# Two steps at a time on TensorE, with four score banks, in a recurrent layer and gated attention

## The chip, the cores and the metric

The kernel runs on one core of one Trainium2 chip. The metric is the time of the core in microseconds (us), from runs of the whole program; lower is better.

## The reference

The input x is float32, 2 batches of 2048 tokens with 256 features. A recurrent layer with a residual comes first, then attention with eight heads of 64, whose values and outputs are mixed from five experts by a top-2 choice for each token and head. What is cut here is the layer norm's code and the setup.

```python
x = x + rnn(layernorm(x))        # h = tanh(x_t Wi' + h Wh' + b), over 2048 tokens
# then x = x + attention(layernorm(x)):
q = (x @ Wq).reshape(b, t, h, dh).transpose(0, 2, 1, 3)
k = (x @ Wk).reshape(b, t, h, dh).transpose(0, 2, 1, 3)
wv = _topk_mask(gl_v, SEL) * jax.nn.sigmoid(gl_v)       # gl_v = x @ Ws, 8 heads x 5 experts
v = jnp.einsum('bthe,btek->bhtk', wv, jnp.einsum('btd,edk->btek', x, Wv))
scores = jnp.einsum('bhid,bhjd->bhij', q * scale, k)
probs = jax.nn.softmax(scores, axis=-1)
attn = jnp.einsum('bhij,bhjd->bihd', probs, v)
out = jnp.einsum('bthe,bthk,ekd->btd', _topk_mask(x @ Wd, SEL), attn, Wo)
```

## The kernel before

`prepare` does the layer norms, the recurrence and all products by token; it leaves the normed tokens, the values of each expert and the gates. The change doesn't touch it. `attend` does the attention.

Heads are taken in pairs (two heads of 64 fill 128 partitions). For a pair of heads and 512 queries there is a unit; there are 8 pairs of heads over both batches, 4 units each, 32 units in all. A unit has 16 steps, one for each 128 keys, so there are 512 steps, numbered g; u is the unit and j the step in it. In a step g TensorE does, in the order of the code: `maximum` (L959), which is a coarse score of 128 queries with 512 keys for a later unit, so that the row maxima are known before that unit begins; `shifts` (L982), which writes minus the maxima into a score bank; `scores` (L989), which adds the exact scores to it; and `product` (L1001) of the step two before, the exponentials times the values, into the bank av. The first two and the third work with 64 rows of the array for each head, the two heads side by side (64x128 tiles); the product uses 128 rows and 64 columns for each head (128x64).

PSUM has eight banks. Three of them, s_ps0 to s_ps2, take the scores in turn, one bank for a head and step. mx_ps is two banks that take one maximum of both heads. av, sum_ps and misc are one each. sum_ps holds the running sum of the first head's exponentials, which VectorE adds there (`add_low`, L868); the second head's is added by GpSimd in SBUF. misc takes everything else, one thing after the other: projections of later queries and keys (L943, two for each unit), the turned maxima (L967), the sums (L1010), the sums turned to columns (L1016), the outputs turned to rows (L1023), and for the output rows their turning (L1044) and their projection (L1060). A list MISC holds the order of these uses, and `misc_free` makes each wait for the reader of the one before.

The other engines: ScalarE turns scores into exponentials (`probs`, L1135), five steps of which are kept, and copies from misc. VectorE reduces each maximum (L843), which frees mx_ps, adds to sum_ps, inverts the sums (`inverse`), weighs the rows with them (`weigh_rows`, L880), and adds the residual to an output row (`finish`, L891). GpSimd adds up the second head's exponentials (L814), mixes values and outputs. Each engine has its own order, written out by a loop over g; semaphores connect them. There is no scheduler. After the last step a tail follows, in which eight of the 32 blocks of output rows (128 tokens each) are turned and projected.

## Time and profile before

| | |
|---|---|
| median of 3 runs | 1868.93 us (1868.32 to 1869.97) |
| the profiled execution | 1870.13 us, its span 1868.2 us |
| TensorE (PE) busy | 1758.0 us, 94% |
| GpSimd (POOL) | 1301.9 us, 70% |
| VectorE (DVE) | 1095.2 us, 59% |
| ScalarE (ACT) | 780.3 us, 42% |
| mean granted TensorE clock | 0.974 of full speed |
| chain that ended last | PE 81%, DVE 4%, issue 3% |

The attention loop runs from about 281 us to 1830 us of the span. In the profile, PE is TensorE's matmuls, and their ends are modelled: a matmul may be shown as still busy when its successor has begun, so the distance between two starts says more than a duration. Groups of the same line are merged in a timeline, and "x4" says how many instructions stand in a row; one float32 matmul is two such instructions. The number in brackets is how long the engine was idle before, and who ended that.

### The profile page before, as it was taken

To read this page: it belongs to the slowest core of one execution; us is meant where nothing else is said; L and a number is where in the kernel's file an instruction comes from. 1 tells how busy PE (TensorE), PEld (TensorE's weight loads), DVE (VectorE), ACT (ScalarE), POOL (GpSimd) and SP (SyncE) were. 2 spreads that over 40 slices of the span, in tenths; PEclk is the share of its full clock that TensorE was granted. 3 is DMA by queue.
4 is the path that set the end of the run, shared out by engine and by line. 5 is a ranking of instruction groups with operands and counts; after the bars stand their busy time and mean duration, and the time that the engine had idled before them with its cause. 6 is when DMAs were issued, how large, how long until landed. Compare 5 with 4: busy or idle time off the path is not lost.

```text
span 1868.2 us, 24529 instructions
## 1 busy us (share of the span) xinstructions
PE 1758.0 (94%) x8281; PEld 725.4 (39%) x8281; DVE 1095.2 (59%) x1530; ACT 780.3 (42%) x1581; POOL 1301.9 (70%) x1088
## 2 busy tenths in 40 slices
PE   6968569999999999999999999999999999999997
PEld 6964223333333333333333333333333333333333
DVE  7038646666666666666666665656565556666621
ACT  2323214444444444444444444444444444444442
POOL 1015286777788888888888887776787778876663
PEclk9978879999999999999999999999999999999997
DMA  2003631111111111111111121112111111000002
GB/s 110 0 24 124 187 120 37 43 37 37 38 43 37 37 37 43 38 38 37 36 51 52 51 70 38 55 56 61 35 49 56 49 47 50 1 1 1 15 20 51
DMA packets 64120, 89.30 MB, mean 48 GB/s; under 512 B 5312, under 2 KB 45312, under 8 KB 63488
## 3 DMA queue, kind: packets, MB, share of 16 engines
q1 hardware_dynamic: 64000, 87.79, 15.1%
q8 instruction: 64, 1.05, 0.2%
q14 instruction: 56, 0.46, 0.1%
HBM read 67.32 MB, written 20.45 MB: 47 GB/s over the span
## 4 chain that ended last, share of the span: by engine, by line
PE 81%; DVE 4%; issue 3%; POOL 0%; DMA 0%; ACT 0%; DVEq 0%; SPq 0%; ACTq 0%
PE av L1001 26%; PE s_ps L989 22%; PE mx_ps L959 12%; PE s_ps L982 6%; PE misc L943 6%; PE misc L1060 2%; PE misc L1010 1%; DVE sum_ps L868 1%; DVE tops L843 1%; PE misc L967 1%; PE misc L1016 1%; PE misc L1023 1%; DVE o_rows L880 1%; PE mx_ps L1060 1%; PE misc L1044 1%
## 5 line engine op out<-in xcount | busy, mean ns | idle before, releaser
L843 DVE TENSOR_REDUCE tops<-mx_ps 128x2 f32<-128x1024 f32 x512 | 627.0, 1225 | 594.0 <-PE mx_ps L959 593.7
L1135 ACT ACTIVATE probs<-s_ps 128x512 f32<-128x512 f32 x1024 | 555.8, 595 | 683.8 <-PE s_ps L989 683.8
L814 POOL TENSOR_TENSOR sum_hi<-sum_hi,probs 128x512 f32<-128x512 f32 x448 | 570.7, 1274 | 262.9 <-ACT probs L1135 261.7
L1001 PE MATMUL av<-probs,v_sb 128*64 128x512 f32 x2048 | 552.1, 618 | 0.0
L989 PE MATMUL s_ps<-q_s,k_s 64*128 64x512 f32 x2048 | 533.3, 590 | 0.0
L868 DVE TENSOR_TENSOR sum_ps<-probs,sum_ps 128x512 f32<-128x512 f32 x448 | 307.5, 686 | 31.3 <-ACT probs L1135 31.1
L959 PE MATMUL mx_ps<-k_hi,q_hi 64*128 64x512 f32 x1024 | 266.3, 503 | 20.1 <-DVE tops L843 20.1
L1001 PEld LDWEIGHTS av<-probs,v_sb 128*64 128x64 f32 x2048 | 101.3, 134 | 387.6 <-issue 387.6
L959 PEld LDWEIGHTS mx_ps<-k_hi,q_hi 64*128 64x128 f32 x1024 | 99.4, 184 | 342.0 <-DVE tops L843 252.8
L989 PEld LDWEIGHTS s_ps<-q_s,k_s 64*128 64x128 f32 x2048 | 198.9, 185 | 44.5
L982 PE MATMUL s_ps<-shift_t,pick 64*128 64x512 f32 x1024 | 214.8, 398 | 0.0
L787 POOL TENSOR_TENSOR mixed_o<-o_rows,gates 128x640 f32<-128x640 f32 x128 | 158.6, 1262 | 10.0 <-DVE o_rows L880 9.9
L757 POOL TENSOR_TENSOR mixed_v<-xv_c,gates 128x640 f32<-128x640 f32 x128 | 158.4, 1259 | 10.2 <-DMA xv_c<-xv_dram 9.0
L199 POOL TENSOR_SCALAR xn<-x_sb,sm 128x256 f32<-128x256 f32 x32 | 42.9, 1354 | 148.8 <-DVEq L290 148.8
L943 PE MATMUL misc<-xc,w_pair 128*128 128x512 f32 x228 | 112.4, 615 | 15.6 <-DVE o_rows L880 13.7
L982 PEld LDWEIGHTS s_ps<-shift_t,pick 64*128 64x128 f32 x1024 | 101.2, 186 | 7.8 <-ACT probs L1135 5.7
L814 POOL TENSOR_TENSOR sum_hi<-probs 128x512 f32<-128x512 f32 x32 | 40.7, 1272 | 81.6 <-ACT probs L1135 81.6
L764 POOL TENSOR_TENSOR mixed_v<-mixed_v 128x512 f32<-128x512 f32 x64 | 81.5, 1273 | 6.1 <-ACT probs L1135 2.6
L799 POOL TENSOR_TENSOR acc<-acc,mixed_o 128x640 f32<-128x640 f32 x48 | 74.5, 1552 | 0.2
L794 POOL TENSOR_TENSOR acc<-acc,mixed_o 128x640 f32<-128x640 f32 x48 | 74.4, 1550 | 0.2
L943 PEld LDWEIGHTS misc<-xc,w_pair 128*128 128x128 f32 x228 | 38.8, 190 | 91.5 <-issue 91.5
L435 ACT ACTIVATE h_t<-z,bias 128x128 f32 (+1 forms) x96 | 30.1, 363 | 59.4 <-PE z L330 57.5
(125 smaller groups left out, 1224.6 us busy)
## 6 DMA issues: line engine op xcount, KB each, us to landing
xc<-x2t_dram SPq DMA_DIRECT2D x60, 512.0 KB, 4.2
xv_c<-xv_dram SPq DMA_DIRECT2D x64, 320.0 KB, 4.3
xv_dram<-tok_sb SPq DMA_DIRECT2D x32, 160.0 KB, 1.8
x_sb<-x SPq DMA_DIRECT2D x4, 1024.0 KB, 7.8
x_dram<-x_sb SPq DMA_DIRECT2D x8, 512.0 KB, 5.5
x2t_dram<-xn_t SPq DMA_DIRECT2D x8, 512.0 KB, 3.3
x<-x_dram SPq DMA_DIRECT2D x32, 128.0 KB, 3.8
out<-y SPq DMA_DIRECT2D x64, 64.0 KB, 2.1
```

The source lines that it names most:

```text
L757: linked(e.tensor_tensor(mixed_v[:, j], xv_c[t % 3][:, j].unsqueeze(1).to_broadcast([P, 2, E, DH]), gates[:, j0 + j, p % PAIRS * 2:p % PAI ...
L764: linked(e.tensor_tensor(m[:, :, 0:4:2, :], m[:, :, 0:4:2, :], m[:, :, 1:4:2, :], ALU.add), v_link, v_links)
L787: linked(e.tensor_tensor(mixed_o[:, j], o_rows[:, 2 * batch + j].unsqueeze(2).to_broadcast([P, 2, E, DH]), gates[:, j0 + j, H + 2 * hp:H + ...
L814: e.tensor_tensor(a, a0, x, ALU.add).then_inc(hi_added, 1)
L843: v.tensor_reduce(tops[:, u % 2, i, c, :], mx_ps[:], AX.X, ALU.max).then_inc(mx_free, 1)
L868: v.tensor_tensor(sum_ps[:], x, former, ALU.add).then_inc(lo_added, 1)
L943: ins = mm(bank_of(key), w_pair[p % 2][:, k, 0 if what == "k" else 1, :], tokens[:, k, :], start=(k == 0), stop=(k == DC - 1))
L959: ins = mm(mx_ps[:, h, :], q_hi[u % SLOTS][HALVES[h], i * P:(i + 1) * P], k_hi[p % 2][HALVES[h], c * CH:(c + 1) * CH], start=True, stop=True)
L982: mm(s_ps[n % 3][:], pick[HALVES[h], :], shift_t[u % 2][HALVES[h], :], start=True, stop=False)
L989: mm(s_ps[n % 3][:], k_s[p % 2][HALVES[h], j * P:(j + 1) * P], q_s[u % SLOTS][HALVES[h], :], start=False, stop=True).then_inc(s_full, 1)
L1001: ins = mm(av[HALVES[h], :], v_sb[p % 2][:, j, h, :], probs[g % PBUF][:, h, :], start=(j == 0), stop=(j == UNIT - 1))
L1135: a(probs[g % PBUF][:, h, :], s_ps[n % 3][:], ACT.Exp, scale=SCALE).then_inc(exp_done, 1)
```

## The change

TensorE's loop takes two steps at a time (a pair, or BLOCK): maximum, shifts and scores of the first, the same of the second, then the two products of the pair before. A fourth score bank takes misc's place. A pair of steps uses two banks for its first step and the other two for its second (`pair_of`), in turned order in the next pair. What used misc is listed in BESIDE by pairs, at most two things each, stands after the pair's products, and writes the banks of the pair's first step, whose exponentials are read by then. mx_ps, av and sum_ps stay as they are; the first head's sum was in PSUM before and stays there.

ScalarE, VectorE and GpSimd follow in pairs: the other engines' work on what stands beside a pair is done at the start of the next pair. ScalarE copies the turned rows (`rows_over`), and VectorE multiplies the output gates by the inverse sums (chosen, 128x40) instead of weighing the rows. Six steps of probs are kept instead of five. The first projections use s_ps3 and av for q 1 and q 2. Turned output rows stand at other steps, three for each of the last two units instead of four, so ten blocks of rows are left for the tail, in which the last unit's sums and rows are now turned ahead of the projections.

```diff
-LAG_AV = 2
+BLOCK = 2
 LEAD = 20
-PBUF = 5
+PBUF = 6
...
+    if u in (NU - 2, NU - 1) and j in (0, 6, 10):
+        return JT + 3 * (u - NU + 2) + (0, 6, 10).index(j)
     return None
+
+
+def projected_in(g):
+
+    return turned_in(g - BLOCK) if g >= BLOCK else None
...
-IN_TAIL = 2 * JT - 2 * NCH
-
-MISC = ["maxima 0"]
-for _g in range(STEPS):
+IN_TAIL = JT + 6
...
+    if _u and _j == 2:
+        _what.append(("sums", _u - 1))
+    if _u and _j == 4:
+        _what += [("columns", _u - 1), ("rows", _u - 1)]
+    if _j == 12 and _u < NU - 1:
+        _what.append(("shift", _u + 1))
+    if turned_in(_g) is not None:
+        _what.append(("turned", turned_in(_g)))
+    if projected_in(_g) is not None:
+        _what.append(("projected", projected_in(_g)))
+    BESIDE[_g] = _what
+
+
+def pair_of(g):
+
+    n, second = divmod(g, BLOCK)
+    return (n + second) % 2
...
+        def beside(what, of):
+
+            g = next(g for g in BESIDE if (what, of) in BESIDE[g])
+            return s_ps[2 * pair_of(g) + BESIDE[g].index((what, of))]
 
         def bank_of(key):
-            return FIRST_BANK.get(key, misc[:])
+            return FIRST_BANK[key] if key in FIRST else beside("projection", PROJECTIONS[key])[:]
+
+        def shift_bank(u):
+            return beside("shift", u) if u else sum_ps
...
                 def inverse(u):
+                    p, c = divmod(u, NCH)
+                    b, hp = divmod(p, PAIRS)
                     eng.wait_ge(sums_turned, u + 1)
-                    v.reciprocal(inv[:], misc[:].rearrange("p (i h n) -> p i h n", i=4, h=2)[:, :, :, 0]
-                                 ).then_inc(inv_ready, 1)
-
-                def weigh_rows(u):
-                    eng.wait_ge(o_turned, u + 1)
-                    eng.wait_ge(inv_ready, u + 1)
+                    v.reciprocal(inv[:], columns_bank(u)[:].rearrange("p (i h n) -> p i h n", i=4, h=2)[:, :, :, 0]
+                                 ).then_inc(inv_known, 1)
+                    eng.wait_ge(inv_known, u + 1)
                     if u:
                         eng.wait_ge(o_mixed, 2 * u)
-                    v.tensor_tensor(o_rows[:].rearrange("p i h d -> p (i h) d"),
-                                    misc[:].rearrange("p (n d) -> p n d", d=DH),
-                                    inv[:].rearrange("p i h -> p (i h)").unsqueeze(2).to_broadcast([P, 8, DH]), ALU.mult
-                                    ).then_inc(o_ready, 1)
+                    v.tensor_tensor(chosen[:], gates[:, b * JT + 4 * c:b * JT + 4 * c + 4, H + 2 * hp:H + 2 * hp + 2, :],
+                                    inv[:].unsqueeze(3).to_broadcast([P, 4, 2, E]), ALU.mult).then_inc(inv_ready, 1)
...
                 for m in range(UNIT):
                     maximum(m)
-                for g in range(STEPS + 2):
+                for g in range(0, STEPS + BLOCK, BLOCK):
                     u, j = divmod(g, UNIT)
-                    if g < STEPS:
-                        for m in maxima_in(g):
+                    if g and projected_in(g - BLOCK) is not None:
+                        finish(projected_in(g - BLOCK))
+                    if j == 6 and u:
+                        inverse(u - 1)
+                    for step in range(g, min(g + BLOCK, STEPS)):
+                        for m in maxima_in(step):
                             maximum(m)
-                    if 1 <= g <= STEPS:
-                        add_low(g - 1)
-                    if j == 5 and u and g < STEPS:
-                        inverse(u - 1)
-                    if j == 7 and u and g < STEPS:
-                        weigh_rows(u - 1)
-                    if g >= 2 and rows_in(g - 2) is not None:
-                        finish(rows_in(g - 2))
+                    for step in range(max(g - BLOCK, 0), g):
+                        add_low(step)
...
+                def first_read(g, n):
+
+                    pe.wait_ge(exp_done, 2 * g + n + 1)
+
+                def beside_read(what, of):
+
+                    if what == "projection":
+                        pe.wait_ge(kept, of + 1)
+                    elif what == "sums":
+                        pe.wait_ge(sums_kept, of + 1)
...
+                    n, second = divmod(g, BLOCK)
                     for h in range(2):
-                        n = 2 * g + h
-                        if n >= 3:
-                            pe.wait_ge(exp_done, n - 2)
-                        mm(s_ps[n % 3][:], pick[HALVES[h], :], shift_t[u % 2][HALVES[h], :], start=True, stop=False)
+                        if second:
+                            others = BESIDE[g - 1 - BLOCK] if n else ()
+                            if h < len(others):
+                                beside_read(*others[h])
+                            elif n:
+                                pe.wait_ge(exp_done, 2 * (g - 1 - BLOCK) + h + 1)
+                        elif n:
+                            pe.wait_ge(exp_done, 2 * (g - 1) + h + 1)
+                        mm(s_ps[2 * pair_of(g) + h][:], pick[HALVES[h], :], shift_t[u % 2][HALVES[h], :],
+                           start=True, stop=False)
...
+                for g in range(0, STEPS, BLOCK):
+                    for step in (g, g + 1):
+                        for m in maxima_in(step):
+                            maximum(m)
+                        shifts(step)
+                        scores(step)
+                    if g:
+                        product(g - 2)
+                        product(g - 1)
+                    for n, (what, of) in enumerate(BESIDE[g]):
+                        first_read(g, n)
+                        if what == "projection":
+                            project(list(PROJECTIONS)[of])
+                        elif what == "sums":
+                            sum_up(of)
...
+                product(STEPS - 2)
+                product(STEPS - 1)
                 sum_up(NU - 1)
+                for f in range(IN_TAIL, IN_TAIL + 2):
+                    turn_acc(f)
                 turn_sums(NU - 1)
-                project_rows(IN_TAIL)
-                project_rows(IN_TAIL + 1)
                 turn_rows(NU - 1)
-                for f in range(IN_TAIL + 2, IN_TAIL + 4):
-                    turn_acc(f)
+                for f in range(IN_TAIL, IN_TAIL + 2):
                     project_rows(f)
...
+                def rows_over(u):
+                    act.wait_ge(o_turned, u + 1)
+                    if u:
+                        act.wait_ge(o_mixed, 2 * u)
+                    a(o_rows[:].rearrange("p i h d -> p (i h d)"), rows_bank(u)[:], ACT.Copy).then_inc(o_ready, 1)
...
-                for g in range(STEPS + 2):
+                for g in range(0, STEPS + BLOCK, BLOCK):
                     u, j = divmod(g, UNIT)
-                    if g >= 1 and projection_in(g - 1):
-                        keep(projection_in(g - 1))
-                    if j == 1 and u:
+                    if u and j == 2:
                         sums_over(u - 1)
-                    if j == 2 and u:
                         outputs_over(u - 1)
-                    if j == 4 and u and g < STEPS:
-                        keep_sums(u - 1)
-                    if j == 14 and u < NU - 1:
-                        shift_over(u + 1)
-                    if g >= 1 and rows_in(g - 1) is not None:
-                        turned_over(rows_in(g - 1))
-                    for h in range(2 if g < STEPS else 0):
-                        exponential(g, h)
+                    for what, of in BESIDE[g - BLOCK] if g else ():
+                        if what == "projection":
+                            keep(list(PROJECTIONS)[of])
+                        elif what == "sums":
+                            keep_sums(of)
```

TensorE, steps 12 and 13 of a unit, before. mx_ps is the maximum, s_ps the shifts (from shift_t) and the scores (from q_s), av the product.

```order
L959 MATMUL mx_ps<-k_hi0,q_hi1 128x512 x2
L982 MATMUL s_ps0<-shift_t1,pick 128x512
L982 MATMUL s_ps1<-shift_t1,pick 128x512
L989 MATMUL s_ps0<-q_s3,k_s1 128x512
L989 MATMUL s_ps1<-q_s3,k_s1 128x512
L1001 MATMUL av<-probs0,v_sb1 64x512 x2
L959 MATMUL mx_ps<-k_hi0,q_hi1 128x512 x2
L982 MATMUL s_ps2<-shift_t1,pick 128x512
L982 MATMUL s_ps0<-shift_t1,pick 128x512
L989 MATMUL s_ps2<-q_s3,k_s1 128x512
L989 MATMUL s_ps0<-q_s3,k_s1 128x512
L1001 MATMUL av<-probs1,v_sb1 64x512 x2
```

The same two steps on TensorE, now:

```order
L988 MATMUL mx_ps<-k_hi0,q_hi1 128x512 x2
L1017 MATMUL s_ps0<-shift_t1,pick 128x512
L1017 MATMUL s_ps1<-shift_t1,pick 128x512
L1024 MATMUL s_ps0<-q_s3,k_s1 128x512
L1024 MATMUL s_ps1<-q_s3,k_s1 128x512
L988 MATMUL mx_ps<-k_hi0,q_hi1 128x512 x2
L1017 MATMUL s_ps2<-shift_t1,pick 128x512
L1017 MATMUL s_ps3<-shift_t1,pick 128x512
L1024 MATMUL s_ps2<-q_s3,k_s1 128x512
L1024 MATMUL s_ps3<-q_s3,k_s1 128x512
L1036 MATMUL av<-probs4,v_sb1 64x512 x2
L1036 MATMUL av<-probs5,v_sb1 64x512 x2
```

The first product has moved from between the two maxima to behind the second scores.

VectorE where a block of output rows is finished (y), before. tops is the reduction of a maximum.

```order
L868 TENSOR_TENSOR sum_ps<-probs,sum_ps 128x512
L843 TENSOR_REDUCE tops<-mx_ps 128x2
L868 TENSOR_TENSOR sum_ps<-probs,sum_ps 128x512
L891 TENSOR_TENSOR y<-misc,x_0 128x256
L843 TENSOR_REDUCE tops<-mx_ps 128x2
```

VectorE at the like place, now:

```order
L878 TENSOR_REDUCE tops<-mx_ps 128x2 x2
L885 TENSOR_REDUCE shift<-tops 128x8
L903 TENSOR_TENSOR sum_ps<-probs,sum_ps 128x512 x2
L922 TENSOR_TENSOR y<-s_ps,x_0 128x256
L878 TENSOR_REDUCE tops<-mx_ps 128x2 x2
L903 TENSOR_TENSOR sum_ps<-probs,sum_ps 128x512 x2
```

Two reductions now stand in a row with both additions behind them, and y stands directly ahead of a pair's reductions.

## Rows read from the trace of the kernel before

**Rows 1.** The page's first section: busy us, share, instructions of each engine

```profile
PE 1758.0 (94%) x8281; PEld 725.4 (39%) x8281; DVE 1095.2 (59%) x1530; ACT 780.3 (42%) x1581; POOL 1301.9 (70%) x1088
```

**Rows 2.** The page's costliest groups: busy, mean ns, idle before, who ended it

```profile
L943 PE MATMUL misc<-xc,w_pair 128*128 128x512 f32 x228 | 112.4, 615 | 15.6 <-DVE o_rows L880 13.7
```

**Rows 3.** Timeline of one ordinary step: start us, us, engine, line, op

```profile
452.61 0.50 PE L959 MATMUL mx_ps<-k_hi,q_hi 64*128 64x512 f32 x2
...
452.95 0.40 PE L982 MATMUL s_ps<-shift_t,pick 64*128 64x512 f32 x2
...
453.16 1.23 DVE L843 TENSOR_REDUCE tops<-mx_ps 128x2 f32<-128x1024 f32 x1 [0.71 <-PE mx_ps L959]
453.19 1.02 PE L989 MATMUL s_ps<-q_s,k_s 64*128 64x512 f32 x4
...
454.14 1.08 PE L1001 MATMUL av<-probs,v_sb 128*64 128x512 f32 x4
454.24 1.09 ACT L1135 ACTIVATE probs<-s_ps 128x512 f32<-128x512 f32 x2 [1.45 <-PE s_ps L989]
454.30 0.69 DVE L868 TENSOR_TENSOR sum_ps<-probs,sum_ps 128x512 f32<-128x512 f32 x1
...
455.15 0.50 PE L959 MATMUL mx_ps<-k_hi,q_hi 64*128 64x512 f32 x2
```

**Rows 4.** Timeline at the loop's start, where a step has no product yet

```profile
283.13 0.50 PE L959 MATMUL mx_ps<-k_hi,q_hi 64*128 64x512 f32 x2
...
283.67 1.23 DVE L843 TENSOR_REDUCE tops<-mx_ps 128x2 f32<-128x1024 f32 x1 [3.64 <-PE mx_ps L959]
283.70 1.03 PE L989 MATMUL s_ps<-q_s,k_s 64*128 64x512 f32 x4
...
284.95 0.50 PE L959 MATMUL mx_ps<-k_hi,q_hi 64*128 64x512 f32 x2 [0.22 <-DVE tops L843]
```

**Rows 5.** Timeline of TensorE where the sums follow a product

```profile
434.46 1.08 PE L1001 MATMUL av<-probs,v_sb 128*64 128x512 f32 x4
...
435.37 0.59 PE L1010 MATMUL misc<-sum_lo,ones 128*64 128x512 f32 x1
...
436.33 0.50 PE L959 MATMUL mx_ps<-k_hi,q_hi 64*128 64x512 f32 x2
```

**Rows 6.** Timeline of TensorE in a late step without a maximum

```profile
1821.88 0.51 PE L982 MATMUL s_ps<-shift_t,pick 64*128 64x512 f32 x2
...
1824.18 0.50 PE L982 MATMUL s_ps<-shift_t,pick 64*128 64x512 f32 x2
```

**Rows 7.** Timeline where output rows are turned, projected and finished in the loop

```profile
1278.21 0.55 PE L1044 MATMUL misc<-ident,acc_in 128*128 128x128 f32 x3
...
1281.21 1.54 PE L1060 MATMUL misc<-wo_sb,acc_t 128*128 128x256 f32 x5
...
1282.60 0.38 PE L1060 MATMUL misc<-wo_sb,acc_t 64*128 64x256 f32 x1
...
1283.25 1.23 DVE L843 TENSOR_REDUCE tops<-mx_ps 128x2 f32<-128x1024 f32 x1 [1.89 <-PE mx_ps L959]
...
1284.98 0.42 DVE L891 TENSOR_TENSOR y<-misc,x 128x256 f32<-128x256 f32 x1
```

**Rows 8.** Timeline of TensorE in the tail, projections of output rows

```profile
1840.89 1.73 PE L1060 MATMUL mx_ps<-wo_sb,acc_t 128*128 128x256 f32 x6 [0.72 <-ACT acc_t L1167]
...
1843.82 1.73 PE L1060 MATMUL mx_ps<-wo_sb,acc_t 128*128 128x256 f32 x6 [0.72 <-ACT acc_t L1167]
...
1856.48 3.20 PE L1060 MATMUL mx_ps<-wo_sb,acc_t 128*128 128x256 f32 x6 [0.72 <-ACT acc_t L1167]
...
1861.23 3.19 PE L1060 MATMUL mx_ps<-wo_sb,acc_t 128*128 128x256 f32 x6 [0.72 <-ACT acc_t L1167]
```

**Rows 9.** Windows of the tail: PE, PEld, DVE, ACT, POOL busy, then granted clock

```profile
1844.00:1848.00 4.00, 2.43 (x11) 1.38 (x11) 0.42 (x1) 0.54 (x2) 3.78 (x4) 1.00 0.37 92
1848.00:1852.00 4.00, 3.28 (x10) 1.58 (x9) 0.42 (x1) 0.54 (x2) 3.84 (x3) 0.55 0.19 49
```

More of the change, by code:

```diff
@@ L528 @@
 STEP_OF = {projection_in(_g): _g for _g in range(STEPS) if projection_in(_g)}
-IN_TAIL = 2 * JT - 2 * NCH
-MISC = ["maxima 0"]
-for _g in range(STEPS):
+IN_TAIL = JT + 6
+BESIDE = {}
+for _g in range(0, STEPS, BLOCK):
     _u, _j = divmod(_g, UNIT)
+    _what = []
     if projection_in(_g):
-        MISC.append(projection_in(_g))
-    if _j == 3 and _u:
-        MISC.append(f"sums {_u - 1}")
-    if _j == 4 and _u:
-        MISC.append(f"columns {_u - 1}")
-    if _j == 6 and _u:
-        MISC.append(f"rows {_u - 1}")
-    if _j == 13 and _u < NU - 1:
-        MISC.append(f"maxima {_u + 1}")
-    if rows_in(_g) is not None:
-        MISC.append(("turned", rows_in(_g)))
-    if _g and rows_in(_g - 1) is not None:
-        MISC.append(("projected", rows_in(_g - 1)))
-MISC += [f"sums {NU - 1}", f"columns {NU - 1}", f"rows {NU - 1}"]
+        _what.append(("projection", PROJECTIONS[projection_in(_g)]))
+    if _u and _j == 2:
[12 more added lines that the diff above has]
+    return (n + second) % 2
 def summed(g):
@@ L596, in attend @@
         wo_sb = sb("wo_sb", [P, 3, D])
-        s_ps = [psum(f"s_ps{n}", [P, CH]) for n in range(3)]
+        s_ps = [psum(f"s_ps{n}", [P, CH]) for n in range(4)]
         mx_ps = psum("mx_ps", [P, 2, CH])
         av = psum("av", [P, CH])
-        misc = psum("misc", [P, CH])
         sum_ps = psum("sum_ps", [P, CH])
@@ L696, in _ @@
                     load_tokens(key)
-                for g in range(STEPS + LAG_AV + 1):
+                for g in range(STEPS + 4):
                     p, s = divmod(g, PAIR)
@@ L1005, in sum_up @@
                 def sum_up(u):
-                    misc_free(f"sums {u}")
                     pe.wait_ge(lo_out, u + 1)
@@ L1047, in project_rows @@
                 def project_rows(f):
-                    if tail_rows(f):
-                        if f >= IN_TAIL + 2:
-                            pe.wait_ge(y_ready, f - 1)
-                        bank = mx_ps[:, f % 2, 0:D]
-                    else:
-                        misc_free(("projected", f))
-                        bank = misc[:, 0:D]
+                    if tail_rows(f) and f >= IN_TAIL + 2:
+                        pe.wait_ge(y_ready, f - 1)
+                    bank = projected_bank(f)
                     if f == 0:
@@ L1078, in _ @@
                 turn_shift(0)
-                for g in range(STEPS):
-                    u, j = divmod(g, UNIT)
-                    for m in maxima_in(g):
-                        maximum(m)
-                    shifts(g)
-                    scores(g)
-                    if g >= LAG_AV:
-                        product(g - LAG_AV)
-                    if j == 3 and u:
-                        sum_up(u - 1)
-                    if projection_in(g):
-                        project(projection_in(g))
-                    if j == 4 and u:
-                        turn_sums(u - 1)
-                    if j == 6 and u:
-                        turn_rows(u - 1)
-                    if j == 13 and u < NU - 1:
-                        turn_shift(u + 1)
-                    if rows_in(g) is not None:
-                        turn_acc(rows_in(g))
-                    if g and rows_in(g - 1) is not None:
-                        project_rows(rows_in(g - 1))
@@ L1101, in _ @@
-                for g in range(STEPS - LAG_AV, STEPS):
-                    product(g)
-                turn_acc(IN_TAIL)
-                turn_acc(IN_TAIL + 1)
+                for g in range(0, STEPS, BLOCK):
[13 more added lines that the diff above has]
+                            sum_up(of)
+                        elif what == "columns":
+                            turn_sums(of)
+                        elif what == "rows":
+                            turn_rows(of)
+                        elif what == "shift":
+                            turn_shift(of)
+                        elif what == "turned":
+                            turn_acc(of)
+                        elif what == "projected":
+                            project_rows(of)
@@ L1164, in turned_over @@
                         act.wait_ge(rows_done, f - 1)
-                    bank = s_ps[f % 3] if tail_rows(f) else misc
+                    bank = turned_bank(f)
                     a(acc_t[f % 2][:, 0:2, :], bank[:, 0:2 * P].rearrange("p (c n) -> p c n", c=2), ACT.Copy)
```

149 lines of the change are left out of this document (78 added, 71 removed).

## The prediction, made before the changed kernel was run

> **What bounds the kernel now.** I read the page's first line first [rows 1]: TensorE is busy for 94% of the span, every other engine for 70% or less. Then the timeline of one ordinary step in the attention loop [rows 3], since 512 such steps make up most of the span. A step has four groups on TensorE: a maximum (mx_ps), the shifts and the scores of two heads (both s_ps), and the product with the values (av). From one maximum to the next are 455.15 - 452.61 = 2.54 us, and from the maximum to the product 454.14 - 452.61 = 1.53 us, which leaves 1.01 us from the product to the next maximum. No group waits for another engine. VectorE's reduction of a maximum starts at 453.16, which is 0.55 us after the maximum, and takes 1.23 us, so mx_ps is free at 1.78 us into the step. The next maximum comes at 2.54, so 0.76 us are spare. ScalarE ends its two exponentials 2.72 us into the step, also with room, since the bank that the next step needs first was read long before. So the loop is bound by TensorE's own order of work, and by what may follow what.
>
> Two waits of other work matter. The projections into misc leave TensorE idle for 15.6 us in all, mostly until VectorE has read the rows out of the one bank misc [rows 2]. And TensorE changes the form of its groups: maximum, shift and score run as 64x128 tiles, the product as 128x64 tiles. What such a change costs can be read where a product is followed by the summing matmul of the same form [rows 5]: 435.37 - 434.46 = 0.91 us, against 1.01 to a maximum. So a change costs about 0.10 us.
>
> The rule that speaks for this edit is of the Trainium skill, TensorEngine Tiling (Array Packing), Key Properties: changing the tiling mode drains the engine. By that rule, two of the four changes in every two steps go, 256 x 2 x 0.10 = 51 us less. The trace agrees on the 0.10 us.
>
> **The change: the pair of steps.** The new order in a pair is maximum, shifts, scores, maximum, shifts, scores, product, product, and then what stands beside it. It removes two changes of form. But it also takes the product away that stood between two maxima. There is still one mx_ps, and every maximum waits for the reduction of the last one. The very sequence occurs once before, at the loop's start, where no product runs yet [rows 4]: a maximum at 283.13, scores at 283.70, the next maximum not before 284.95, and this is 1.82 us after the first. The reduction started at 283.67 and took 1.23, so it ended at 284.90, and 0.05 us later TensorE went on. Scores to their successor of the same form last 0.95 - 0.10 = 0.85 us (the 0.95 is 454.14 - 453.19 [rows 3]), so TensorE would be ready at 283.70 + 0.85 = 284.55: it stands for 0.4 us. This is the wait that takes the place of the drain.
>
> A pair then costs: 1.82 from first to second maximum; 1.53 from there to the first product; and two products and the way to the next maximum. For the last, product, sum and maximum [rows 5] is the same sequence, as the sum has the product's size and form: 436.33 - 434.46 = 1.87. The sum is 5.22 us, against 2 x 2.54 = 5.08. The difference of 0.14 is small between terms that are read to 0.01 each; from finer reading of the same groups I take 0.136 and keep 0.11 to 0.16. Queued behind the waiting maximum are the second shifts, scores and both products, so all of it moves. Maxima stand in the first 492 steps, 246 pairs: 246 x 0.136 = +33.5 us (27 to 39).
>
> The last 10 pairs have no maximum and no such wait. A step there lasts 1824.18 - 1821.88 = 2.30 us [rows 6], and a pair saves two changes of form plus some of the weight load that one hides: 0.20 to 0.50, I take 0.36, so 10 x -0.36 = -3.6 us.
>
> **The other edits.** (a) misc goes. What used it now writes the bank of a pair's first step, whose exponentials ended long before the products do. So the 15.6 us go: -16 us (0 to -18). What is late next is the second shift of the next pair, which waits for that bank's reader. A projection is read by two ScalarE passes (two passes last 1.09 [rows 3]); they begin about 0.1 us after the next pair, and end at 1.2, while the second shift comes at 1.82 + 0.34 = 2.16. Cover 0.9 us, and the exponentials, due at 1.63, aren't late either. (b) Turning the sums and the rows now stand in one place, with one change of form less in 31 units: -3 us (0 to -6). (c) The weighing of o_rows moves: ScalarE copies the rows, one pass of 0.55, VectorE multiplies 128x40 gates by the inverse sums instead of 128x512 rows. The small product is not in the trace; it costs more than nothing and less than the 128x256 addition's 0.42 [rows 7]. It comes before the pair's reductions, but its input is there before the pair begins, and the reduction isn't due before 0.55. Hidden, cost 0 (0 to +3). (d) VectorE adds the output rows (y) now ahead of the pair's reductions, not behind an addition. The last piece of a row's projection runs beside the next maximum, 1282.60 + 0.38 = 1282.98. With y's 0.42 behind it the reduction can start about 1283.45, not 1283.25 [rows 7]: 0.2 us in 18 pairs, and as the reduction is now what TensorE waits for, +3.6 us (0 to +5). (e) VectorE's two additions of a pair (0.69 each) follow the second reduction, which ends at 1.82 + 0.55 + 1.23 = 3.6; they end at 5.0, before the next reduction is due at 5.22 + 0.55. (f) GpSimd keeps its work, 70% busy over the span [rows 1], and pairs get longer; a sixth buffer of probs gives it and VectorE one step more. Nothing. SyncE's loads are issued one step later, two projections ahead of use. Nothing.
>
> (g) Two of the output rows move from the loop to the tail, where ten stand now instead of eight. In the loop a row costs about 0.5 for turning (its group lasts 0.55) and 1.49 for projecting (a reduction stands 0.55 behind its maximum; 1283.25 - 0.55 - 1281.21) [rows 7], so -2 x 2.0 = -4 us. In the tail a row lasts 1843.82 - 1840.89 = 2.93 us at a granted clock of 2.4 GHz, and 1861.23 - 1856.48 = 4.75 at 1.2 GHz; the clock fell after some 8 us of this loosely filled stretch [rows 8, 9]. Two rows more are 5.9 if at full clock. Turning unit 31's rows now goes ahead of two projections, so that GpSimd's mixing is ready earlier and the later rows don't wait for it (under 1 us). I take +5 (if the clock holds, -2; if both rows are slow, +9).
>
> **Sum.** +33.5 - 3.6 - 16 - 3 + 3.6 - 4 + 5 = +15.5 us. The profiled execution took 1870.1 us (span 1868.2 and 1.9 around it), 1.2 above the median 1868.9. So 1870.1 + 15.5 = 1885.6 in its terms and 1884 as a median, 0.8% slower. What this measurement can tell from no change is about 0.2%, 3.7 us.
>
> **Rivals.** First, faster by the changes of form: the second maximum doesn't wait, and in each of 256 pairs two changes go, 0.10 each. That is -51 in place of +33.5 - 3.6, so about 1870 - 51 - 16 - 3 + 4 - 4 + 5 = 1805, median 1804. It is also what the Trainium skill's drain rule, cited above, says if nothing takes the drain's place. Against it are the 1.82 us of [rows 4]: one reduction of 1.23 would have to be 0.4 shorter. 4%.
>
> Second, the pair costs no more than before (5.08), because a maximum that comes while TensorE stands idle runs quicker, or two products in a row save more than the sum's 1.87 says. Then 33.5 goes, and it is 1870 - 3.6 - 16 - 3 + 4 - 4 + 5 = 1852, median 1851. For it: misc's 15.6 us are sure to be seen. Against it: the four differences come from a trace in which the same groups repeat to 0.01 us. 8%.
>
> Third, a wash: the pair costs 5.15, 0.07 more, and so 17 us; with the rest 1869, median 1868. The cost of a pair alone decides between these cases: from 5.15 on the kernel isn't faster. 13%.
>
> Fourth, slower still: ahead of the second shift a reader of the borrowed bank is late (ScalarE has up to four passes to do at the start of a unit's second pair, and an addition of VectorE before them), or the longer idle time lowers the granted clock in places. 0.3 us in each of the 8 x 32 pairs would be 77 us; 0.3 in two pairs of a unit 19 us, which gives 1903. I see cover of 0.9 us in the rows, so 12%.
>
> **How the numbers follow.** Forecast 63%, its own range 1876 to 1893 from the bounds of the pair (-7/+6), of (a) and of the tail (-7/+4). For 8 in 10 the range goes down through most of the wash and up toward the fourth case: 1867 to 1897. Faster by over 0.2%: 4 + 8 = 12%. Within: 13%. Slower: 63 + 12 = 75%.
>
> **What would show it.** In the changed kernel's timeline: second maximum 1.82 us after the first, and TensorE idle before it for about 0.4 us (less what the modelled ends of matmuls hide), released by the reduction; pairs 5.22 us apart; in the table of waits "mx_ps, waited for tops" rises by far, and the projections' wait is gone; VectorE's share falls a little, ScalarE's rises by 32 passes. Ten rows in the tail. A pair of 4.9 us or less, or a second maximum 1.5 us after the first, makes the forecast wrong; waits at the second shift speak for the fourth case.

## The result, and the profile after

The changed kernel takes 1876.09 us (median of 6 runs, 1874.32 to 1876.84), the one before 1868.70 in the same comparison (6 runs, 1867.55 to 1871.72). The ratio is 1.0036, with a 95% interval of 1.0023 to 1.0049: slower by 7.4 us at the medians. The forecast was 1884 us, slower by 15. The direction and the range held (at the edge of the forecast's own 1876 to 1893), but less than half of the forecast difference came. The two profiled executions are 1870.13 and 1875.50 us, 5.4 apart; the sums below are in their terms.

The page of the changed kernel: busy times, the chain that ended last by engine and by line, and four of the costliest groups (busy us, mean ns, then idle before and who ended it).

```profile
PE 1714.7 (92%) x8281; PEld 746.2 (40%) x8281; DVE 1126.1 (60%) x1530; ACT 801.9 (43%) x1613; POOL 1299.1 (69%) x1088
...
PE 67%; DVE 19%; issue 1%; DMA 0%; ACT 0%; SPq 0%; ACTq 0%; DVEq 0%
...
L1024 PE MATMUL s_ps<-q_s,k_s 64*128 64x512 f32 x2048 | 533.6, 590 | 0.0
L1036 PE MATMUL av<-probs,v_sb 128*64 128x512 f32 x2048 | 495.7, 605 | 0.0
L988 PE MATMUL mx_ps<-k_hi,q_hi 64*128 64x512 f32 x1024 | 266.9, 504 | 84.8 <-DVE tops L878 84.8
...
L972 PE MATMUL s_ps<-xc,w_pair 128*128 128x512 f32 x240 | 120.4, 624 | 0.0
```

Beside [rows 1], TensorE is busy 43 us less in a kernel that takes longer. The chain went through VectorE for 4% of the span before and for 19% now. The idle time ahead of the maxima is 84.8 us, released by the reduction (tops); it was 20.1. The projections (L972) wait for nothing, where [rows 2] had 15.6. ScalarE has the 32 passes more that were forecast (1613 against 1581 instructions); VectorE's share, forecast to fall a little, rose from 59% to 60%.

One pair on TensorE, in the changed kernel's timeline (start us, us, engine, line, op):

```profile
705.49 0.50 PE L988 MATMUL mx_ps<-k_hi,q_hi 64*128 64x512 f32 x2
705.83 0.40 PE L1017 MATMUL s_ps<-shift_t,pick 64*128 64x512 f32 x2
706.06 1.02 PE L1024 MATMUL s_ps<-q_s,k_s 64*128 64x512 f32 x4
707.31 0.50 PE L988 MATMUL mx_ps<-k_hi,q_hi 64*128 64x512 f32 x2 [0.23 <-DVE tops L878]
707.65 0.39 PE L1017 MATMUL s_ps<-shift_t,pick 64*128 64x512 f32 x2
707.88 1.02 PE L1024 MATMUL s_ps<-q_s,k_s 64*128 64x512 f32 x4
708.83 1.94 PE L1036 MATMUL av<-probs,v_sb 128*64 128x512 f32 x8
710.70 0.50 PE L988 MATMUL mx_ps<-k_hi,q_hi 64*128 64x512 f32 x2
```

Here is the forecast's pair: the second maximum 707.31 - 705.49 = 1.82 us after the first, held by the reduction; the products 1.52 after that; the next pair 1.87 after the products; 5.21 in all. The bracket shows only 0.23 of the wait, since the ends of matmuls are modelled: the scores are drawn as 1.02 long, though behind 707.88 their successor starts after 0.95.

So the pair is as forecast, and the rest of the sum has to hold the difference. I divide the span by ScalarE's exponentials, whose starts mark the units in every kernel (us from the span's start, and lengths worked out from them):

| kernel | first exponential | units 0 to 29 | units 30 and 31 | last exponential to end |
|---|---|---|---|---|
| before | 280.93 | 1454.04 | 93.38 | 39.89 |
| after | 276.56 | 1474.09 | 86.45 | 36.52 |
| difference | -4.37 | +20.05 | -6.93 | -3.37 |

The four differences add up to +5.4. Most of the first lies in `prepare`, which the change does not touch: the first matmul of `attend` starts at 227.90 us instead of 231.85, which is 3.95 of the 4.37. In the changed kernel and the runs below that share its code up to there, the first exponential came at 276.0 to 281.1 us, so this difference tells nothing of the change. What it would be in a mean of executions isn't known; the other three columns repeat to about 0.4 us between kernels that share the code in question.

### The profile page after: what moved, and what is told of

It reads as the page before. It is cut to its first block, busy times and chain, and to the rows that moved or that the text cites. A ratio compares the mean times of both kernels' runs of the same rounds, so it can differ in the third digit from the quotient of the medians.

```text
span 1873.6 us, 24597 instructions
## 1 busy us (share of the span) xinstructions
PE 1714.7 (92%) x8281; PEld 746.2 (40%) x8281; DVE 1126.1 (60%) x1530; ACT 801.9 (43%) x1613; POOL 1299.1 (69%) x1088
## 4 chain that ended last, share of the span: by engine, by line
PE 67%; DVE 19%; issue 1%; DMA 0%; ACT 0%; SPq 0%; ACTq 0%; DVEq 0%
PE av L1036 26%; DVE tops L878 17%; PE s_ps L1024 12%; PE mx_ps L988 12%; PE s_ps L972 6%; PE s_ps L1017 3%; PE s_ps L1086 2%; PE s_ps L1044 1%; DVE chosen L914 1%; PE s_ps L1050 1%; PE s_ps L996 1%; PE mx_ps L1086 1%; PE s_ps L1074 1%; DVE y L922 0%; PE mx_ps L972 0%
## 5 line engine op out<-in xcount | busy, mean ns | idle before, releaser
L1036 PE MATMUL av<-probs,v_sb 128*64 128x512 f32 x2048 | 495.7, 605 | 0.0
L988 PE MATMUL mx_ps<-k_hi,q_hi 64*128 64x512 f32 x1024 | 266.9, 504 | 84.8 <-DVE tops L878 84.8
L1036 PEld LDWEIGHTS av<-probs,v_sb 128*64 128x64 f32 x2048 | 124.3, 136 | 340.1 <-ACT probs L1160 181.5
L823 POOL TENSOR_TENSOR mixed_o<-o_rows,chosen 128x640 f32<-128x640 f32 x128 | 158.6, 1261 | 11.7 <-ACT o_rows L1190 9.3
L972 PE MATMUL s_ps<-xc,w_pair 128*128 128x512 f32 x240 | 120.4, 624 | 0.0
L972 PEld LDWEIGHTS s_ps<-xc,w_pair 128*128 128x128 f32 x240 | 41.2, 191 | 76.6 <-ACT probs L1160 46.2
L806 POOL TENSOR_TENSOR v_sb<-mixed_v 128x256 f32<-128x256 f32 x64 | 46.6, 729 | 19.4 <-PE av L1036 13.5
```

The source lines that it names most:

```text
L823: linked(e.tensor_tensor(mixed_o[:, j], o_rows[:, 2 * batch + j].unsqueeze(2).to_broadcast([P, 2, E, DH]), chosen[:, 2 * batch + j].unsque ...
L972: ins = mm(bank_of(key), w_pair[p % 2][:, k, 0 if what == "k" else 1, :], tokens[:, k, :], start=(k == 0), stop=(k == DC - 1))
L988: ins = mm(mx_ps[:, h, :], q_hi[u % SLOTS][HALVES[h], i * P:(i + 1) * P], k_hi[p % 2][HALVES[h], c * CH:(c + 1) * CH], start=True, stop=True)
L1036: ins = mm(av[HALVES[h], :], v_sb[p % 2][:, j, h, :], probs[g % PBUF][:, h, :], start=(j == 0), stop=(j == UNIT - 1))
```

## The experiments

The first theory was that the pair costs more because the second maximum waits for VectorE's reduction; its rival, that pairing costs in another way, by the order itself or by the borrowed banks. On the tail, theory C was that the clock fell in the kernel before because TensorE waited for GpSimd's mixing; its rival E, that the order of the tail's first instructions decides whether it holds.

### The second maximum later

The products stay together, but the pair's second maximum stands behind the second scores, which gives the reduction time (from the fifth pair on).

```diff
+                    late = list(maxima_in(g + 1)) if g >= 8 else []
                     for step in (g, g + 1):
                         for m in maxima_in(step):
-                            maximum(m)
+                            if m not in late:
+                                maximum(m)
                         shifts(step)
                         scores(step)
+                    for m in late:
+                        maximum(m)
```

> The changed kernel, but the pair's second maximum stands behind the second scores (shifts, scores, shifts, scores between the two maxima). Theory W (the wait of the second maximum for the reduction ate the gain): maxima are then 2.5 and 2.3 us apart, both over 1.82, no wait is left, a pair falls from 5.21 to 4.7 to 4.85 us, and 246 pairs give -90 to -120 us: 1756 to 1786 us. Rival V (the order of forms matters little; another engine holds the pair at about the old length, VectorE with its two reductions and two additions in a row, or ScalarE): 1840 us or more.

Measured: 1750.22 us, ratio 0.9379 [0.9366, 0.9393] to the kernel before (1866.45 in this comparison). Its pair:

```profile
703.41 0.50 PE L988 MATMUL mx_ps<-k_hi,q_hi 64*128 64x512 f32 x2
703.75 0.39 PE L1017 MATMUL s_ps<-shift_t,pick 64*128 64x512 f32 x2
703.99 1.02 PE L1024 MATMUL s_ps<-q_s,k_s 64*128 64x512 f32 x4
704.44 0.80 PE L1017 MATMUL s_ps<-shift_t,pick 64*128 64x512 f32 x2
705.08 1.02 PE L1024 MATMUL s_ps<-q_s,k_s 64*128 64x512 f32 x4
705.53 0.80 PE L988 MATMUL mx_ps<-k_hi,q_hi 64*128 64x512 f32 x2
706.26 1.94 PE L1036 MATMUL av<-probs,v_sb 128*64 128x512 f32 x8
708.13 0.50 PE L988 MATMUL mx_ps<-k_hi,q_hi 64*128 64x512 f32 x2
```

The maxima are 2.12 and 2.60 us apart (I expected 2.5 and 2.3), no bracket is left, and the pair takes 708.13 - 703.41 = 4.72 instead of 5.21. The instructions are the same, so the theory of the wait holds: it costs 0.49 us a pair, and without it two steps together are 0.36 cheaper than twice 2.54. Units 0 to 29 take 1348.22 us, 106 less than before. The time is 6 us below the range that I expected.

### The products apart

Each product again stands behind its step's scores; all other edits stay.

```diff
                         shifts(step)
                         scores(step)
-                    if g:
-                        product(g - 2)
-                        product(g - 1)
+                        if g:
+                            product(step - 2)
```

> The changed kernel, but each step's product follows its own scores again, as in the kernel before; banks, what stands beside a pair and the other engines stay in pairs. Theory W: no maximum waits, a pair takes 2 x 2.54 = 5.08 us, 0.13 less than now, 246 pairs: -32 us, 1844 us, so that the rest of the change alone is 25 us faster than the kernel before. Rival (the pair's cost is in the waits for borrowed banks, not in the maximum): 1870 us or more.

Measured: 1834.81 us, 0.9828 [0.9814, 0.9842]. TensorE has the step of before, now from 702.41 to 704.95:

```profile
702.41 0.50 PE L988 MATMUL mx_ps<-k_hi,q_hi 64*128 64x512 f32 x2
702.75 0.40 PE L1017 MATMUL s_ps<-shift_t,pick 64*128 64x512 f32 x2
702.99 1.02 PE L1024 MATMUL s_ps<-q_s,k_s 64*128 64x512 f32 x4
703.94 1.08 PE L1036 MATMUL av<-probs,v_sb 128*64 128x512 f32 x4
704.95 0.50 PE L988 MATMUL mx_ps<-k_hi,q_hi 64*128 64x512 f32 x2
```

So the rest of the change alone is a gain, borrowed banks included, and standing products together with the wait takes back 1876.1 - 1834.8 = 41 us. Units 0 to 29 take 1430.36, 23.7 less than before, where the terms (a) and (b) gave about 18; the time is 9 us below the 1844 that I expected.

### Half the reduction

The reduction reads the first 256 of each 512 columns, so the maxima are those of half the keys; all other work is the same.

```diff
-                    v.tensor_reduce(tops[:, u % 2, i, c, :], mx_ps[:], AX.X, ALU.max).then_inc(mx_free, 1)
+                    v.tensor_reduce(tops[:, u % 2, i, c, :], mx_ps[:, :, 0:CH // 2], AX.X, ALU.max).then_inc(mx_free, 1)
```

> The changed kernel, but VectorE's reduction of a maximum reads only the first 256 of each 512 columns, so that it lasts about 0.6 us less; the maxima are then taken over half of the keys. Theory W: mx_ps is free before the first scores are through, the second maximum comes 1.44 instead of 1.82 us after the first, a pair takes 4.72 to 4.85 us: -88 to -120 us, 1756 to 1788 us. Rival (TensorE needs the time itself): within 10 us of 1876.

Measured: 1740.35 us, 0.9329 [0.9314, 0.9343]. The order of TensorE is the changed kernel's, and yet the pair is 695.50 - 690.78 = 4.72:

```profile
690.78 0.50 PE L988 MATMUL mx_ps<-k_hi,q_hi 64*128 64x512 f32 x2
...
692.07 0.54 PE L988 MATMUL mx_ps<-k_hi,q_hi 64*128 64x512 f32 x2
...
695.50 0.50 PE L988 MATMUL mx_ps<-k_hi,q_hi 64*128 64x512 f32 x2
```

The second maximum comes 1.29 us after the first (I expected 1.44), so TensorE had been held for 1.82 - 1.29 = 0.53. The time is 16 us below the expected range. Units 0 to 29 take 1348.38, as with the late maximum to 0.2 us. Of the 10 us between the two medians the profiled executions show 6.3 ahead of the loop, where the many first reductions are shorter too (first exponential at 269.94 against 276.23). Two quite different edits that let mx_ps be free in time give the same loop, so the wait for the reduction is what the pair cost, and not the order. The borrowed banks are the same in both edits; that they cost nothing is shown by the products apart, and between 290 and 1600 us TensorE has no idle time ahead of a borrowed bank in either of them or in the changed kernel.

### The tail's order alone, in the kernel before

The last unit's sums and rows are turned ahead of the two first projections, and VectorE weighs the rows ahead of finishing two blocks; two blocks of output rows more, as in the changed kernel, are not in it. Shown is TensorE's part of the edit.

```diff
+                sum_up(NU - 1)
                 turn_acc(IN_TAIL)
                 turn_acc(IN_TAIL + 1)
-                sum_up(NU - 1)
                 turn_sums(NU - 1)
+                turn_rows(NU - 1)
                 project_rows(IN_TAIL)
                 project_rows(IN_TAIL + 1)
-                turn_rows(NU - 1)
```

> The kernel before with the changed kernel's order in the tail: sums first, the last unit's rows turned ahead of the two first projections; eight rows stay in the tail. Theory C (in the kernel before the waits for GpSimd's mixing thinned TensorE's work in the tail until its clock fell; without them it holds): the four last rows take 2.93 instead of 4.75 us, -7 us, and 1 us of waits goes: 1860 to 1862 us. Rival D (the clock falls after some 8 us of this thin stretch whatever waits there are, and in the changed kernel it held for another reason): -1 us, 1867 to 1868 us.

Measured: 1859.34 us, 0.9962 [0.995, 0.9974]; from the last exponential to the end 32.34 us instead of 39.89. In the kernel before, the timeline of GpSimd and TensorE in the tail has this:

```profile
1835.39 0.66 PE L1016 MATMUL misc<-ident,sums_t 128*128 128x128 f32 x4 [0.70 <-ACT sums_t L1153]
...
1840.65 2.47 POOL L787 TENSOR_TENSOR mixed_o<-o_rows,gates 128x640 f32<-128x640 f32 x2 [9.88 <-DVE o_rows L880]
...
1844.81 1.53 POOL L799 TENSOR_TENSOR acc<-acc,mixed_o 128x640 f32<-128x640 f32 x1
...
1846.40 0.55 PE L1044 MATMUL s_ps<-ident,acc 128*128 128x128 f32 x3 [0.85 <-POOL acc L799]
```

In the middle of the tail TensorE waited for GpSimd's sum (acc) of one block, and behind that wait the windows of [rows 9] go from full clock to half. The window ahead of them:

```profile
1840.00:1844.00 4.00, 2.56 (x12) 1.47 (x11) 1.00 (x2) 1.08 (x4) 3.27 (x3) 1.00 0.41 107
```

With the new order the mixing starts at 1834.15, that wait is gone, and the granted clock (the column behind the five engines) stays:

```profile
1840.00:1844.00 4.00, 2.64 (x11) 1.69 (x12) 0.42 (x1) 1.03 (x4) 3.92 (x3) 1.00 0.29 73
1844.00:1848.00 4.00, 3.28 (x15) 1.78 (x13) 0.42 (x1) 0.54 (x2) 1.62 (x2) 1.00 0.41 97
1848.00:1852.00 4.00, 2.90 (x13) 1.53 (x12) 0.85 (x2) 0.89 (x4) 0.00 (x0) 1.00 0.36 98
```

The new order also takes away the 0.70 us for which TensorE waited for ScalarE's copy of the sums at 1835.39; a wait of 0.30 for the inverse sums comes in its place.

### The tail's old order, in the changed kernel

```diff
                 turn_sums(NU - 1)
-                turn_rows(NU - 1)
                 for f in range(IN_TAIL, IN_TAIL + 2):
                     project_rows(f)
+                turn_rows(NU - 1)
```

> The changed kernel, but in the tail the last unit's rows are turned behind the two first projections again, as in the kernel before. Theory C (the clock fell before because rows 28 to 31 had to wait for GpSimd's mixing and so thinned TensorE's work): here four rows stand between, the mixing is 3.3 us later but still in time, no wait arises, and the clock holds: within 2 us of the changed kernel, 1874 to 1878 us. Rival E (the place of the turning in itself decides whether the clock holds): the clock falls, five or more rows take 4.75 instead of 2.93 us, +8 to +13 us, 1884 to 1889 us.

Measured: 1877.54 us, 1.0056 [1.0041, 1.0071], against 1.0036 for the changed kernel; the tail lasts 36.62 us, as with the new order (36.52), and the projections of its last eight rows stand 2.92 to 2.93 apart. The mixing begins 3 us later beside the tail's start, but six rows now stand ahead of the last unit's four, where four stood before, and TensorE waits for GpSimd nowhere:

```profile
1850.21 2.48 POOL L823 TENSOR_TENSOR mixed_o<-o_rows,chosen 128x640 f32<-128x640 f32 x2 [7.50 <-ACT o_rows L1190]
...
1852.36 0.55 PE L1074 MATMUL s_ps<-ident,acc 128*128 128x128 f32 x3
1852.76 1.54 POOL L829 TENSOR_TENSOR acc<-acc,mixed_o 128x640 f32<-128x640 f32 x1
...
1855.28 0.55 PE L1074 MATMUL s_ps<-ident,acc 128*128 128x128 f32 x3
```

So it isn't the place of the turning as such (E falls). C is borne out: where TensorE didn't wait for the mixing, in all three kernels whose windows I read (this one, the one above and the changed kernel), the clock stayed at 2.4 GHz. It isn't isolated, though: none of the three has the 0.70 us wait for the sums either, and none of these kernels has one of the two waits without the other. How thin the work must be for a fall isn't shown.

### The small product behind the reductions

The timeline of the changed kernel at the third pair of a unit, where the gates are multiplied by the inverse sums (chosen):

```profile
826.06 0.21 DVE L909 RECIPROCAL inv<-s_ps 128x8 f32<-128x8 f32 x1 [0.92 <-PE s_ps L1050]
826.24 1.28 POOL L849 TENSOR_TENSOR sum_hi<-sum_hi,probs 128x512 f32<-128x512 f32 x1
826.30 1.28 DVE L914 TENSOR_TENSOR chosen<-gates,inv 128x40 f32<-128x40 f32 x1
826.39 0.19 PEld L988 LDWEIGHTS mx_ps<-k_hi,q_hi 64*128 64x128 f32 x2 [0.17 <-issue]
826.39 0.50 PE L988 MATMUL mx_ps<-k_hi,q_hi 64*128 64x512 f32 x2
...
827.50 1.21 DVE L878 TENSOR_REDUCE tops<-mx_ps 128x2 f32<-128x1024 f32 x1
...
828.77 0.50 PE L988 MATMUL mx_ps<-k_hi,q_hi 64*128 64x512 f32 x2 [0.80 <-DVE tops L878]
```

40 elements in a partition take 1.28 us, the product ends 0.06 after GpSimd's addition beside it, and the reduction starts 0.56 us late (827.50, not 826.39 + 0.55 = 826.94). The second maximum comes 2.38 us after the first instead of 1.82. The theory was that this product is held by GpSimd and costs the difference of the units from the forecast; the rival, that it is hidden, as I had it. The edit takes the product out of `inverse` into a function of its own, `choose` (its code is left out here), and puts it behind both reductions of the pair, with the same operands; nothing else is changed.

```diff
                 for step in range(g, min(g + BLOCK, STEPS)):
                     for m in maxima_in(step):
                         maximum(m)
+                if j == 6 and u:
+                    choose(u - 1)
                 for step in range(max(g - BLOCK, 0), g):
                     add_low(step)
```

> The changed kernel, but the small product chosen stands behind the pair's two reductions on VectorE. In the changed kernel it lasts 0.20 to 1.28 us, and always ends 0.06 us after the GpSimd instruction that was running when it began; the pair at steps 6 and 7 of a unit then has its second maximum 2.0 to 2.3 us after the first. Theory P (it is held by GpSimd's instruction, and holds back the reduction and so the second maximum): the interval is 1.82 again in all units, -6 to -8 us, 1868 to 1870 us, unless GpSimd, whose mixing gets its gates some 3 us later, is late elsewhere. Rival (these intervals have another cause): no change, 1874 to 1878 us.

Measured: 1869.96 us (12 runs), 1.0013 [1.0004, 1.0021]. The 95% interval lies below the changed kernel's. The second maximum at steps 6 and 7 comes 1.82 us after the first in each of the units 1 to 29, where it came after 1.82 to 2.38 in the changed kernel. Units 0 to 29 take 1467.35 us, 6.7 less.

### The inverse sums in PSUM

That the product ends with GpSimd's instruction may be for its operands, which are both in SBUF (P1), or because any instruction of VectorE is slow at this place (P2). The reciprocals now go beside the sums in their PSUM bank, and the product, in its old place ahead of the reductions, reads one operand from SBUF and one from PSUM.

```diff
-                    v.reciprocal(inv[:], columns_bank(u)[:].rearrange("p (i h n) -> p i h n", i=4, h=2)[:, :, :, 0]
-                                 ).then_inc(inv_known, 1)
+                    cols = columns_bank(u)[:].rearrange("p (i h n) -> p i h n", i=4, h=2)
+                    v.reciprocal(cols[:, :, :, 1], cols[:, :, :, 0]).then_inc(inv_known, 1)
...
-                                    inv[:].unsqueeze(3).to_broadcast([P, 4, 2, E]), ALU.mult).then_inc(inv_ready, 1)
+                                    cols[:, :, :, 1:2].to_broadcast([P, 4, 2, E]), ALU.mult).then_inc(inv_ready, 1)
...
                     elif what == "columns":
-                        pe.wait_ge(inv_known, of + 1)
+                        pe.wait_ge(inv_ready, of + 1)
```

The last lines are TensorE's: the bank is free only when the product has read it.

> The changed kernel, but the inverse sums are written beside the sums in their PSUM bank, so that chosen reads the gates from SBUF and the inverses from PSUM instead of both from SBUF. Theory P1 (an operation of VectorE whose both inputs and output are in SBUF is held while a GpSimd instruction runs, one with an input in PSUM is not): chosen lasts 0.2 to 0.3 us in all 32 units, and the time is as with chosen out of the way, 1868 to 1870 us. Rival P2 (held whatever its operands' place): 0.2 to 1.28 us as now, 1874 to 1878 us.

Measured: 1870.32 us (12 runs), 1.0016 [1.0007, 1.0024]. One line each of the same view, all 32 instances by duration (least, median, largest, in ns); first the changed kernel:

```profile
L914 DVE TENSOR_TENSOR chosen<-gates,inv x32: 199/911/1278, 343.7 to 1843.1; 128x40 f32<-128x40 f32 x32
```

Then with one operand in PSUM:

```profile
L914 DVE TENSOR_TENSOR chosen<-gates,s_ps x32: 195/196/197, 346.0 to 1837.9; 128x40 f32<-128x40 f32 x32
```

The product takes 0.196 us every time, beside the same GpSimd work (at 825.25 an addition of 1.28 us runs, and the product takes 0.20 from 825.49). P1 holds. Units 0 to 29 take 1466.57 us, 7.5 less than in the changed kernel.

The Trainium skill, SBUF — State Buffer, Who interferes with whom, has the rule: a VectorE instruction with two inputs in SBUF contends with a GpSimd instruction that reads SBUF; the ports that they share are an exclusive lock, and the order of issue decides which of the two is blocked; with at most one input in SBUF, outside the 2-port modes, the VectorE instruction doesn't contend. The traces agree, with 0.199 to 1.278 us against 0.195 to 0.197. Of its two sides no run here shows the other, GpSimd held by VectorE.

### The late maximum and PSUM together

Both edits of the late maximum and of the inverse sums in PSUM, to see if their gains add up.

> The pair's second maximum behind the second scores, and the inverse sums in PSUM as in the run beside it. Theory W: without a wait of TensorE for the reductions a longer or shorter chosen is hidden, so it is no faster than the late maximum alone (1750 us): 1747 to 1751 us. Rival (chosen or VectorE still delays something in that version): 1740 to 1745 us.

Measured: 1748.15 us (5 runs), 0.9361 [0.9348, 0.9375]. Units 0 to 29 take 1347.80 us, against 1348.22 with the late maximum alone: where no maximum waits for the reduction, a slow product ahead of it costs nothing, and the gains don't add. This version and the late maximum alone can't be told apart; both are well below both kernels.

## Why the prediction was right in direction and wrong in size

The stages and the runs price each term. For units 0 to 29, "other edits" is the run with products apart minus before, "the pair" is the run with the inverse in PSUM minus that, and "chosen" the changed kernel minus this.

| term | forecast | measured |
|---|---|---|
| pair, and y ahead of reductions (d), units 0 to 29 | 240 x 0.136 + 16 x 0.2 = +35.8 | 1466.57 - 1430.36 = +36.2 |
| misc's idle time and columns with rows, units 0 to 29 | -18 | 1430.36 - 1454.04 = -23.7 |
| chosen (c) | 0 (0 to +3) | 1474.09 - 1466.57 = +7.5 |
| units 30 and 31 | about -7.4 | -6.9 |
| tail (g) | +5 | -3.4 |
| ahead of the loop | 0 | -4.4, of which 3.95 in unchanged code |
| sum | +15.4 | +5.3 |

(The fourth row is 6 x 0.136 + 2 x 0.2 for the pairs with maxima and rows left, -3.6 for the last ten pairs, -4 for two rows, and -1 for misc.)

**The pair: right.** [Rows 4], [rows 3] and [rows 5], of a place without products, of an ordinary step and of sums behind a product, gave 1.82, 1.53 and 1.87. Measured are 1.82, 1.52 and 1.87, and the sum over 240 pairs is right to 0.4 us. Only the time for which TensorE stands was read too short, 0.4 against 0.53. That the wait is the cause, and takes 0.49 us a pair, is shown by the late maximum and by half the reduction.

**The tail: wrong, the largest miss, 8.4 us.** The step that failed is the +5 in (g): I read "the clock fell after some 8 us of this loosely filled stretch" from [rows 8, 9] and carried the fall over to a tail with other waits. All ten rows ran at the full clock in the changed kernel:

```profile
1852.00:1856.00 4.00, 3.01 (x14) 1.53 (x12) 0.85 (x2) 0.78 (x3) 3.41 (x3) 1.00 0.37 99
1856.00:1860.00 4.00, 2.83 (x12) 1.86 (x13) 0.42 (x1) 0.84 (x4) 0.00 (x0) 1.00 0.27 76
1860.00:1864.00 4.00, 3.28 (x15) 1.66 (x13) 0.42 (x1) 0.54 (x2) 0.00 (x0) 1.00 0.40 93
1864.00:1868.00 4.00, 2.71 (x13) 1.49 (x12) 0.85 (x2) 1.07 (x4) 0.00 (x0) 1.00 0.38 97
```

The same term had "if the clock holds, -2", which is near the -3.4. What I had at hand and passed over is TensorE's wait for GpSimd at 1846.40; I priced it at "under 1 us" as a wait, and not by a fall of the clock behind it. The run of the kernel before with only the tail's order changed gives that price: the tail is 39.89 - 32.34 = 7.5 us shorter, of which the waits themselves are 0.70 + 0.85 - 0.30 = 1.25.

**The small product: wrong, 7.5 us with bounds of 0 to 3.** The step was "it costs more than nothing and less than the 128x256 addition's 0.42". That addition reads one operand from PSUM; the new product reads both from SBUF, and none of the rows I weighed had that. By size the bound was sound (0.196 to 0.20 us when not held), by operands it was not. And "hidden" held only up to a duration of 0.64 us: it starts 0.09 ahead of the maximum, whose reduction is due 0.55 behind it. The median was 0.911.

**The other edits: undervalued by some 6 us.** Turning columns and rows in one place gives 0.15 us a unit (0.49 and 0.53 to the maximum, against twice 0.585), -4.6 in place of -3. The 15.6 us of idle time are gone. In seven of the eight units with output rows in the loop the run with products apart gains 1.11 to 1.17 us, in most others 0.75; I have not located the further 0.4. The y's of (d) cost about 0.11 us in each such pair, 0.2 forecast: a unit with two of them loses 1.39 us between products apart and the inverse in PSUM, one without 1.17, which is 0.146 for each of its eight pairs.

**The gain of the first rival was priced too low.** It took two changes of form at 0.10, 0.20 us a pair, and with the rest 1804. The unstalled pair is 0.36 below, as I had myself taken for the last ten pairs, where a pair has no maximum. The chance of 4% was no error: with this order the reduction takes it all. But the same step hid what the change was worth one line further on: 1750 us, if the second maximum stands behind the second scores. The drain rule of the Trainium skill, TensorEngine Tiling (Array Packing), Key Properties, thus speaks in the right direction, and the trace gives 5.08 - 4.72 = 0.36 us for two changes with all that goes with them.

The errors had both signs (-8.4, -5.7 and -4.4 against +7.5), so the total is nearer than its terms deserve, and the direction owes something to luck too: with the small product out of the way the kernel is only 0.13% to 0.16% slower than before, within the 0.2% that the forecast itself took for no change. The start's part is nearly all an execution's variation; the other three are errors in terms of the sum.

## What to carry to other kernels

When two steps are taken together, look for what both use and what there is only one of: grouping brings its users together, and the time until it is free, which the work in between had covered, becomes a wait; move one of them to the far end of the group before giving the grouping up. An instruction that is new on the way to a wait is priced by its operands and its neighbours, not by its size alone. A wait in a thinly filled stretch of TensorE is priced with the clock too: in the kernel before, two waits of 0.70 and 0.85 us stood ahead of a fall of the clock, and a tail without them was 7.5 us shorter.

## What the runs showed of the hardware

A VectorE product of 128x40 elements takes 0.199 to 1.278 us when both operands are in SBUF, and in the 25 of 32 instances that took over 0.201 it ended 0.05 to 0.06 us after the GpSimd instruction that was running at its start; with one operand in PSUM it takes 0.195 to 0.197. TensorE's granted clock stayed at 2.4 GHz through a tail in which it was busy 2.71 to 3.28 us of every 4, for 24 us (and once 2.64 in the kernel before with the new order), and fell to 1.2 GHz in the kernel before after two such stretches of 2.56 and 2.43. One change of tile form shows 0.10 us by itself; two fewer in a pair, with all that goes with them, gave 0.36.
